# A Mamba block and an eight-expert MLP in one kernel: an order of its own for the set-up and the first chunk

### Which function is being tuned?

```python
def mamba(x):                                  # x: layernorm of the input
    xr = rmsnorm(x) * rms_w @ W_in             # 256 -> 2 * 512
    xs, res = split(xr)
    xs = silu(causal depthwise conv of 4 taps(xs) + conv_b)
    dt, B, C = split(xs @ W_x)                 # 512, 16, 16
    dt = softplus(dt @ W_dt)
    h[t] = exp(-exp(A_log) * dt[t]) * h[t-1] + dt[t] * B[t] * xs[t]    # 512 x 16 states
    y[t] = sum over the 16 states of h[t] * C[t]
    return (y * silu(res)) @ W_out

x = x + mamba(layernorm(x))
x = x + expert_mlp(layernorm(x))               # silu(x @ w1[e]) * (x @ w3[e]) @ w2[e]
```

### Which lines change?

Each engine gets a straight set-up in an order of its own, in place of iteration -1, and a table of its own (`table0`) for the first chunk's scan. Semaphore counts begin at zero, and the places of the products in the four shared banks are worked out over all iterations, in place of one fixed assignment for each iteration. The lines below are cut; what only passes an index on is left out.

```diff
+        wc_first = hb[:, 0:ND, :]
+        SETUP = [
+            (0, "next", "XT", 0, 1.5), (1, "front", "IN", 0, 2.5), (2, "front", "IN", 1, 3.5), (3, "front", "IN", 2, 4.5),
+            (4, "front", "IN", 3, 5.5), (5, "front", "BC", 0, 6.5), (6, "front", "DT", 0, 9.0)]
+        FIRST = [
+            (0, "late", "DT", 1, 3.2), (1, "late", "DT", 2, 4.2), (2, "late", "DT", 3, 5.2), (3, "late", "RES", 0, 5.2),
+            (3, "late", "RES", 1, 5.4), (4, "late", "RES", 2, 6.2), (4, "late", "RES", 3, 6.4), (5, "late x", "XT", 0, 7.4),
+            (6, "front", "IN", 0, 8.2), (6, "front", "IN", 1, 8.4), (7, "front", "IN", 2, 9.2), (7, "front", "IN", 3, 9.4),
+            (8, "front", "CV", 0, 10.2), (9, "front", "CV", 1, 11.2), (10, "front", "CV", 2, 12.2), (11, "front", "CV", 3, 13.2),
...
+            (16, "front", "RES", 3, 18.4), (17, "front", "BC", 0, 20.2), (19, "front", "DT", 0, 23.2), (20, "scan", "YT", 1, 22.5),
...
+        for i in range(-1, E + 1):
+            for at, part, name, k, until in plan(i):
+                on, of = here(part, i)
+                for j in range(BANKS.get(name, 1) if on else 0):
+                    b = min(range(NB), key=lambda b: out_at[b])
+                    made[b] += 1
+                    PLACE[of, name, k * BANKS.get(name, 1) + j] = b, made[b]
+                    out_at[b] = i * Q + until
@@ SyncE @@
-            for ev in events:
-                e.sem_inc(ev.sem, ev.number)
-            for b in range(NB):
-                e.sem_inc(full[b], lacking[b])
-                e.sem_inc(free[b], lacking[b])
             load_x(0)
-            e.dma_start(cw, ...), e.dma_start(cb, ...), e.dma_start(rw, ...), e.dma_start(a_neg, ...)
-            e.dma_start(win, ...), e.dma_start(wx_ld, ...), e.dma_start(wdt_ld, ...), e.dma_start(wout, ...)
-            load_x1(0); load_w13(0); load_w2(0)
+            e.dma_start(wx_ld, ...), e.dma_start(wdt_ld, ...), e.dma_start(win, ...)
+            wait_full(e, -2, "XT", KD - 1)
+            load_x(1)
+            wait_read(e, -1, "BC", 0)
+            e.dma_start(bc_kept[:, :], bc_s).then_inc(bc_out.sem, 16)
+            for g in range(N // SG):
+                load_b(0, g)
+                load_c(0, g)
+            e.wait_ge(s_rw, KD)
+            e.dma_start(win_kept[:, :], w_a[:, :]).then_inc(s_wk, 16)
+            e.wait_ge(s_wc, ND)
+            e.dma_start(wc_kept[:, :], wc_first.rearrange("p a b -> p (a b)")).then_inc(s_wk, 16)
+            e.dma_start(wout, ...)
+            load_x1(0); load_w13(0); load_w2(0)
@@ GpSimd @@
+            front(0, -2)
+            hand_on(0, -1)
+            front(1, -1)
+            u_of(0)(0, -1)
+            for q in range(AHEAD):
+                if q in POOL_BU:
+                    bu(0, q)
+            table0 = [(3, "late", u_of(1)), (4, "late", u_of(2)), (5, "late", u_of(3)), (21, "handed", hand_on),
+                      (22, "next", front), (23, "front", u_of(0)), (25, "front", u_of(1)), (28, "front", u_of(2))]
@@ VectorE @@
+            def convolve_first(d):
+                wait_read(e, -1, "IN", d)
+                e.tensor_scalar(xs[:, d, :], xpre[:, d, 0:TC], cw[:, d, 0:1], None, ALU.mult).then_inc(s_cv, 1)
+                for k in range(1, TAPS):
+                    e.wait_ge(s_cv, TAPS * d + k)
+                    e.scalar_tensor_tensor(xs[:, d, :], xpre[:, d, k:k + TC], cw[:, d, k:k + 1], xs[:, d, :], ALU.mult, ALU.add
+                                           ).then_inc(s_cv, 1)
+            x_stats(0, -2)
+            weights_x()
+            scale_in()
+            weights_c(0)
+            convolve_first(0)
+            convolve_first(1)
+            weights_c(1)
+            convolve_first(2)
+            weights_c(2)
+            convolve_first(3)
+            weights_c(3)
+            x_stats(1, -1)
+            taps()
+            dt_of(0)(0, -1)
+            bu(0, 0)
+            table0 = [(2, "late", dt_of(1)), (3, "late", dt_of(2)), (4, "late", dt_of(3)), (9, "front", convolved(0)),
+                      (10, "front", convolved(1)), (11, "front", convolved(2)), (12, "front", convolved(3)), (14, "scan", gated(0)),
...
@@ ScalarE @@
+            e.dma_start(rw, ...), e.dma_start(cw, ...), e.dma_start(cb, ...), e.dma_start(a_neg, ...)
+            normal(0, -2)
+            turned("XT")(0, -2)
+            before_conv(0, 1, 2, 3)(0, -1)
+            e.preload_act_table(ACT.Silu)
+            for d in range(ND):
+                e.wait_ge(s_cv, TAPS * (d + 1))
+                xs_ok.by(e.activation(xs[:, d, :], xs[:, d, :], ACT.Silu, bias=cb[:, d:d + 1]))
+            e.preload_act_table_set(LOG_EXP)
+            halo_ok.by(e.activation(xpre[:, :, 0:HALO], xpre[:, :, TC:TC + HALO], ACT.Copy))
+            halo_ok.wait(e, 0)
+            normal(1, -1)
+            bc_read(0, -1)
+            softplus(0)(0, -1)
+            u_bank(0, 0)
+            table0 = [(1, "late", softplus(1)), (2, "late", softplus(2)), (3, "late", softplus(3)), (4, "late", res(0, 1)),
+                      (5, "late", res(2, 3)), (6, "late x", turned("XT")), (7, "front", before_conv(0, 1)),
+                      (8, "front", before_conv(2, 3)), (10, "scan", y_read(0)), (13, "scan", silus), (16, "front", res(0, 1)),
...
@@ TensorE @@
-            e.wait_ge(s_c, DVE_CONSTS)
+            weights_x()
+            weights_c(0)
+            jobs["XT"](0)(0, -2)
+            for d in range(ND):
+                jobs["IN"](d)(0, -1)
+            for k in range(1, ND):
+                weights_c(k)
+            jobs["BC"](0)(0, -1)
+            jobs["DT"](0)(0, -1)
```

More of the change, by code:

```diff
@@ new lines, in mamba_moe_layer @@
+        FIRST = [
[3 more added lines that the diff above has]
+            (8, "front", "CV", 0, 10.2), (9, "front", "CV", 1, 11.2), (10, "front", "CV", 2, 12.2), (11, "front", "CV", 3, 13.2),
+            (12, "scan", "YT", 0, 15.4), (15, "front", "RES", 0, 17.2), (15, "front", "RES", 1, 17.4), (16, "front", "RES", 2, 18.2),
+            (16, "front", "RES", 3, 18.4), (17, "front", "BC", 0, 20.2), (19, "front", "DT", 0, 23.2), (20, "scan", "YT", 1, 22.5),
+            (23, "front", "DT", 1, 25.3), (24, "front", "DT", 2, 28.2), (27, "front", "DT", 3, 32.4), (29, "scan", "YT", 2, 31.4),
+            (30, "next", "XT", 0, 31.6)]
@@ new lines, in mamba_moe_layer, with here, plan @@
+        BANKS = {"XT": KD, "OXT": KD}
+        PLACE, made = {}, [0] * NB
+        out_at = [-100.0] * NB
+        def here(part, i):
+            if part in ("late", "late x"):
+                return i == 0, -1
+            if i == -1:
+                return (part in ("front", "next"), -1 if part == "front" else -2)
+            return {"scan": 0 <= i < E, "back": i >= 1, "front": 0 <= i < E - 1, "next": 0 <= i < E - 2}[part], i
+        def plan(i):
+            return SETUP if i == -1 else FIRST if i == 0 else PLAN
@@ L139, in has_front @@
         def has_front(i):
-            return not known(i) or -1 <= i < E - 1
+            return -1 <= i < E - 1
         def has_scan(i):
-            return not known(i) or 0 <= i < E
+            return 0 <= i < E
         def has_back(i):
-            return not known(i) or i >= 1
+            return i >= 1
         def has_next(i):
[L149 to L168, removed]
+            return i < E - 2
@@ L260, in tile_before @@
             return (c, q - by) if q >= by else (c - 1, q - by + Q)
-        s_ld = [sem(f"s_ld{n}") for n in range(5)]
+        s_small, s_wx_in, s_wdt_in, s_wout_in = sem("s_small"), sem("s_wx_in"), sem("s_wdt_in"), sem("s_wout_in")
         s_id = sem("s_id")
-        s_c = sem("s_c")
-        s_ca = sem("s_ca")
+        s_rw = sem("s_rw")
+        s_cd = sem("s_cd")
+        s_an = sem("s_an")
         s_wk = sem("s_wk")
+        s_wb = sem("s_wb")
+        s_wx = sem("s_wx")
         s_tr = sem("s_tr")
-        s_tc = sem("s_tc")
-        POOL_CONSTS, DVE_CONSTS = 12, KD + ND * (TAPS - 1)
+        s_pr = sem("s_pr")
+        s_wc = sem("s_wc")
+        s_cv = sem("s_cv")
+        POOL_CONSTS = 12
         spare = (ubank, ybank, *ebank)
@@ L275, in rows, with run @@
             return t[0, bass.ds(c * TC, TC), :].rearrange("(b p) d -> p b d", p=P)
[L277 to L284, removed]
+        def run(table, table0, group, always=False):
+            for i in range(E + 1):
+                on = {"next": (has_next(i), i + 2, i), "handed": (i < E, i + 1, i), "front": (has_front(i), i + 1, i),
+                      "late": (i == 0, 0, -1), "late x": (i == 0, 1, -1), "scan": (has_scan(i), i, i), "back": (has_back(i), i - 1, i)}
                 for q in range(Q):
-                    if group and (always or has_scan(i)):
+                    if always or has_scan(i):
                         group(i, q)
-                    for at, part, job in table:
+                    for at, part, job in (table0 if i == 0 else table):
                         if at == q and on[part][0]:
[L290 to L296, removed]
```

(105 more changed lines are left out.)

154 lines of the change are left out of this document (62 added, 92 removed).

### What did one profiled run look like?

One profiled execution on the slowest core, in us unless ns is written; L12 is line 12 of the kernel. 1 busy time (PEld: TensorE's weight loads), 2 busy tenths in 40 slices (PEclk: granted clock), 3 DMA queues, 4 the chain that ended last, 5 costly groups with the idle time before them and its releaser, 6 DMA issues.

```text
span 1128.2 us, 12884 instructions
## 1 busy us (share of the span) xinstructions
PE 963.8 (85%) x4112; PEld 601.9 (53%) x4112; DVE 941.9 (83%) x1015; ACT 684.6 (61%) x1148; POOL 896.8 (79%) x497
## 2 busy tenths in 40 slices
PE   3988756898999899998899899989999886777777
PEld 2434444564566456655566456645656555654644
DVE  1127899999999889989999999988998999998611
ACT  2316656677676766677666766677667765665322
POOL 1017799989899889989898989988998979997600
PEclk9999868999999999999999999999999998889789
DMA  8045102601271106510380127210661028001200
GB/s 284 2 169 225 45 14 89 247 0 60 89 294 68 59 11 238 202 38 22 111 339 1 58 78 270 103 59 1 218 232 38 3 94 319 1 1 52 63 0 19
DMA packets 42947, 118.90 MB, mean 105 GB/s; under 512 B 8576, under 2 KB 27008, under 8 KB 32640
## 3 DMA queue, kind: packets, MB, share of 16 engines
q1 hardware_dynamic: 42880, 118.09, 28.4%
HBM read 111.26 MB, written 6.82 MB: 105 GB/s over the span
## 4 chain that ended last, share of the span: by engine, by line
DVE 31%; PE 25%; issue 18%; ACT 15%; POOL 10%; DMA 1%; DVEq 0%; SPq 0%; ACTq 0%; POOLq 0%
DVE ring L588 20%; PE gbank L802 20%; DVE ring L575 8%; POOL hc L476 5%; ACT ebank L659 3%; PE ybank L836 3%; POOL ring L467 3%; ACT hb L783 1%; ACT xs L723 1%; ACT sres L728 1%; ACT xin L767 1%; ACT L729 1%; ACT L719 1%; DVE dt_ L555 1%; ACT L786 1%
## 5 line engine op out<-in xcount | busy, mean ns | idle before, releaser
L476 POOL TENSOR_TENSOR hc<-ring,c_all 128x1024 f32<-128x1024 f32 x256 | 601.2, 2365 | 89.4 <-DVE ring L588 87.0
L588 DVE TENSOR_TENSOR_SCAN ring<-ebank,state,ring 128x512 f32<-128x512 f32 x512 | 624.1, 1268 | 53.1 <-ACT ebank L659 46.8
L659 ACT ACTIVATE ebank<-dt_,a_neg 128x512 f32<-128x512 f32 x512 | 349.5, 689 | 269.5 <-DVE ring L588 267.6
L836 PE MATMUL ybank<-ident,hc 128*128 128x128 f32 x2048 | 278.9, 285 | 89.3 <-ACT yt L744 53.1
L836 PEld LDWEIGHTS ybank<-ident,hc 128*128 128x128 f32 x2048 | 245.0, 147 | 185.7 <-issue 72.8
L467 POOL TENSOR_TENSOR ring<-b_all,u 128x1024 f32<-128x1024 f32 x96 | 227.0, 2365 | 0.0
L575 DVE TENSOR_TENSOR ring<-b_all,ubank 128x1024 f32<-128x1024 f32 x160 | 191.4, 1196 | 0.8 <-ACT ubank L673 0.8
L802 PE MATMUL gbank<-xT,w 128*128 128x512 f32 x320 | 160.9, 644 | 33.7 <-ACT xT L681 20.6
L802 PE MATMUL gbank<-xT,w_a 128*128 128x512 f32 x256 | 122.6, 626 | 5.0 <-DMA w_a<-win_kept 4.1
L802 PE MATMUL gbank<-xs,w_a 128*128 128x512 f32 x256 | 117.6, 604 | 3.9 <-DVE dt_ L555 2.8
L802 PEld LDWEIGHTS gbank<-xT,w 128*128 128x128 f32 x320 | 61.3, 204 | 100.1 <-issue 82.6
(11 more groups left out here) (88 smaller groups left out, 671.9 us busy)
## 6 DMA issues: line engine op xcount, KB each, us to landing
b_all<-bc_kept SPq DMA_DIRECT2D x32, 1024.0 KB, 7.8
c_all<-bc_kept SPq DMA_DIRECT2D x32, 1024.0 KB, 8.5
w<-in_L_ffn_w_dram SPq DMA_DIRECT2D x16, 640.0 KB, 5.0
w_a<-win_kept SPq DMA_DIRECT2D x7, 1024.0 KB, 7.2
w_a<-wc_kept SPq DMA_DIRECT2D x7, 1024.0 KB, 4.8
w2s<-in_L_ffn_w_dram SPq DMA_DIRECT2D x8, 640.0 KB, 5.4
xin<-in_L_attn_x_dram SPq DMA_DIRECT2D x8, 512.0 KB, 3.6
x<-in_L_attn_x_dram SPq DMA_DIRECT2D x8, 512.0 KB, 6.4
```

Source lines behind the costliest of these rows:

```text
L476: ch_ok.by(e.tensor_tensor(hc[:, q % HC, :, :], ring[:, q % RING, :, :], c_all[:, n:n + NG, :], ALU.mult))
L588: h_ok.by(e.tensor_tensor_scan(row, ebank[j % 2][:, :], row, initial=state[:, q, n:n + 1], op0=ALU.mult, op1=ALU.add))
L659: e_ok.by(e.activation(ebank[j % 2][:, :], dt_[:, d, :], ACT.Exp, scale=a_neg[:, d, k:k + 1]))
L836: last = e.matmul(ybank[:, cols(b)], hc[:, q % HC, n, cols(b)], ident[:, :], is_transpose=True, start=(k == 0 and n == 0 and b == 0), stop ...
```

### How long did it take before?

| what | us |
|---|---|
| three runs: median (lowest to highest) | 1130.44 (1128.31 to 1130.59) |
| the profiled execution: its own time | 1130.0 |
| its span in the profile | 1128.2 |
| busy in the span: PE, DVE, POOL, ACT | 963.8, 941.9, 896.8, 684.6 |
| share of the span in the chain that ended last: DVE, PE, issue, ACT, POOL | 31%, 25%, 18%, 15%, 10% |

### What was predicted before the run?

The prediction took PE as the long pole of the unhidden 91.94 us before the first scan. From 1130.4 us it subtracted 35.5 for the earlier scan and added 5 given back: about 1100 us, between 1089 and 1111.

### What happened to the run time?

New time over old: 0.9683, so faster.

The changed kernel took 1094.0 us (median of four runs, 1091.4 to 1095.25) where the kernel before took 1129.51 us beside it: a ratio of 0.9683, with a 95% interval of 0.9661 to 0.9705. That is 35.5 us less. The forecast was 1100 us, between 1089 and 1111.

What follows compares the result with a forecast made beforehand.

Steps and rivals of the forecast that it cites:

- What ends the stretch: Before the first scan: B and C ready near 42 us, read at 46, b_all there near 55.5, scan near 56.5.
- The first weight product: On PE before the first scan: four terms normally taking 3.67 us, doubled for slow first matmuls, ending near 18 us.
- The given-back time: First chunk's scan: three more dt blocks and the gate's reads on already busy engines lose 5 us of the gain.
- The way to the other side: Seven later chunks: new bank assignment makes products wait 5 us each, taking 35 us back, ending near 1135; slower: 0.03.
- The rival reading: Before the first scan: each moved part is worth the time it took in line before; dt some 15 to 18 us.

### Why was the prediction right, and where it was off?

**The main cause.** The first scan starts at 56.93 us in place of 91.94, and those 35.0 us come back whole at the end: the span is 35.5 us shorter, and from the third chunk to the last scan the two kernels take the same 726.8 us. The stretch before the scan was one line of work on TensorE; its work there fell by 21.8 us (17.5 for the convolution and the gate products, most of the rest the same products at a faster rate), it starts 7.1 us earlier, on the weight product instead of waiting for x's norm, and it idles 6.1 us less. With the weight product put back behind B and C alone the kernel took 1105.6 us (11.6 more), with the convolution back on TensorE 1100.7 (6.7 more), with the gate products back ahead of the scan 1100.2 (6.2 more), with dt's last three blocks back ahead of the scan 1095.8 (1.8 more, not separable from nothing by the times, but 2.2 us at the first scan in the trace). With all four back it took 1121.7 us, which accounts for 27.7 of the 35.5 us; most of the rest lies behind dt's first product, where the old order left TensorE idle for 2.83 us and its last three products ran at a granted clock of 0.86 (12.23 us for the three; now all four take 14.00). What in the change does that was not tried alone.

**What ends the stretch: right.** The prediction said that B and C would be ready near 42 us, but be read only near 46, behind the second chunk's norm, and that the load of `b_all` would then set the first scan, near 56.5. They were ready at 41.4, read at 46.6, and the scan started at 56.9. With the read put ahead of the norm the kernel took 1090.0 us, and the first scan started at 53.8 us.

**Sizes on the way there were off, and cancelled; that 56.5 met 56.9 so closely is in part luck.** The first weight product was doubled for slow first matmuls and put to end near 18 us (its own terms give 18.8). In the changed kernel it took 3.67 us like any other and ended at 17.2; the slow matmuls were the sixteen transposes ahead of it, 3.65 us from first to last where the kernel before, at 49.8 us, took 1.97. But the doubling is no mistake in every execution: in the kernel with only the read put ahead of the norm, the same product behind the same transposes took 5.88 us. What decides between the two is open. The transposes began at 9.0 us, not 7.5. The norm's scalars took GpSimd 5.0 us (39.5 to 44.5) where the same chain had taken 2.9 before, while the last weight product, put at 38, was done at 36.8. And the store of B and C took about the 3.4 us carried over from the kernel before (3.65), but five other kernels show 1.64 or 1.65 us; the load of `b_all` took 4.8 us, not 5.66.

**The given-back time: the step that failed.** The prediction charged 5 us to the first chunk's scan, for dt's last three blocks and the gate's reads on engines that were already busy for over 90% of it. Measured: 119.5 in place of 118.5 us, so 1.0, and 0.4 of that came back in the second chunk. The row of busy times was an average over the whole scan (its stretch even reached 6.6 us into the second chunk), and does not say how full the first steps are, where these blocks went. Those steps had room: before, the first eight scans took 15.1 us, with VectorE idle for 1.31 and 1.27 us until ScalarE, which stood at the reads of the next chunk's projections, had made the decay factors; the new table puts these projections later, and the same eight scans, with dt's blocks between them, took 13.0 us.

Nor does either move show a lasting cost. With dt's blocks put ahead again the first eight scans took 11.9 us and the chunk's scan 118.2, so there they cost 1.3 us; but then the second chunk took 124.5 us in place of 123.0. With the gate products put ahead again the first chunk's scan was longer, 121.4 us, and the second chunk shorter, 121.6. Both chunks together took 242.4 us in the changed kernel, 242.7 and 243.0 with the one or the other work ahead, and 241.8 in the kernel before. So the charge of 5 us should have been 1 us or less. The overcharge is 4 of the 6 us by which the forecast of 1100 missed 1094.0; 0.9 is the kernel before, which the sum took at 1130.4 and which ran at 1129.5, and 1.1 is a shorter end behind the last scan (66.5 in place of 67.6 us), whose cause is open.

**The way to the other side did not come.** Waits in the later chunks from the new places in the banks would have cost 5 us in each of seven; the second chunk took 123.0 us in place of 123.4, and those from the third to the last scan 726.8 us in both kernels.

**The rival reading,** that each part is worth the time it took in line, is wrong by much for dt: 18 us lay between its first block and the first scan before, and 1.8 us is what moving the last three out is worth by itself. The weight product is worth 11.6 us of the 18.4 that it took in line, the convolution 6.7 of TensorE's 10.5, the gate 6.2 of 7.0. The last two prices may be up to 2 us too low, as the store of B and C took 2.0 us less in both of these runs than in the changed kernel; the gate's price therefore does not tell the two readings apart.

### What carries over to other kernels?

A set-up that runs through the tables of the steady state pays for everything in it, so write it in an order of its own, begin with what needs only weights, and keep ahead of the first step only what that step reads. Price each part by the chain that it shortens: when several end within a few microseconds of each other, the last one decides, and exchanging two lines on the engine that holds it (4.0 us here) can be worth more than moving whole blocks of work (1.8 us). A busy share averaged over a stage says little of its first steps.

### What did the runs show of the hardware?

A tiny GpSimd operation can wait for VectorE without any semaphore. The first scalar of the second chunk's norm, 128x4 elements, took 0.20 us before and 2.31 us in the changed kernel, where it stood beside the twelve tap matrices on VectorE (39.34 to 41.74 us; GpSimd's row ends at 41.80). With the taps made elsewhere, in the three kernels that had the convolution, the weight product or all four parts back, it took 0.20 us again; where they stayed beside it, 2.31 us each time. Between longer instructions it got in: in the kernel before, two such tiny operations of the first chunk's norm took 0.66 and 0.68 us beside two VectorE instructions of 0.71 us, one wait for each. The timeline of the kernel with the convolution on TensorE:

```profile
49.69 0.20 POOL L432 TENSOR_TENSOR st<-mv,consts 128x4 f32<-128x4 f32 x1 [38.74 <-DVE mv L545]
```

The Trainium skill, page "SBUF — State Buffer", section "SBUF: two separate sides", says that VectorE in a 2-port mode and GpSimd share a port pair by an exclusive lock, and that the loser fully blocks for the other's whole instruction. The trace agrees that GpSimd is held up, and here it stayed so through all twelve; no row says in which mode the twelve ran.

Small loads were slow on a queue of their own. `a_neg`, 32 KB, took 3.1 us to land when SP asked for it ahead of the large weights, and 12.4 us when ACT asked for it beside 3.6 MB on the other queue. ACT began work at 14.79 us for that reason. It cost under half a microsecond, since TensorE was at the weight product until 17.2 us. The page "DMA: Bandwidth & Descriptors" of the Trainium skill, section "Queues, rings and completion order", says that a DMA engine takes turns between the queues that it has work for; the trace agrees: the four small loads, 43 KB in pieces of 4 to 64 bytes, made 1856 packets, the four large ones also 1856, and the last of the small ones landed when the last large one did (14.8 and 14.6 us; the other three at 5.1, 9.7 and 13.4).

The store of B and C, 64 KB, took 3.4 to 3.65 us from its issue to the next issue in the kernel before, in the changed one and in the one with dt's last three blocks put back ahead of the scan, and 1.64 or 1.65 us in the other five. In the five, the DMA engines moved nothing else between these two issues. In the kernel before, the second chunk's x, 512 KB, had been asked for 0.44 us ahead of the store on the same queue. In the changed kernel and in the one with dt's blocks put back, one 16 KB packet of the instruction queue passed while the store ran, and the store's last pieces moved over 1 us after the others; the changed kernel's DMA view from 46 to 52 us counts it:

```profile
q8 instruction: 1, 0.02, 1.0%
```

So in all eight traces the store was slow where something else moved, and quick where nothing did; no run changed this alone. It shifts the first scan by up to 2 us wherever the load of `b_all` ends the stretch.
